# A graph layer's scatter-add: its blocks built by thirds of the nodes, with two PSUM banks and three selection buffers in turn

## What was changed

`A` becomes one array of 98 tiles in thirds of 33, 33 and 32. A build covers one third: one matmul of at most 396 columns into one bank, the two banks in turn, so that it waits for the copy of the build before the last. `R` has three buffers. A period has 42 builds, 14 for each third, spread over all its ticks; the third h of period r is built from tick 14 + 12h after the start of period r-1. Each copy also waits for the one before it (before, a build's own wait implied that). `A` is set to zero in three pieces. Applies run evenly from tick 2 to 35.

```diff
-    HI = (NT + NT // 2 % 2 + 1) // 2 // 2 * 2
-    HIS = ((0, HI), (HI, NT))
+    HI = -(-NT // 3)
+    HIS = ((0, HI), (HI, 2 * HI), (2 * HI, NT))
...
     def build_of(b):
-        return b // (2 * DN), b // DN % 2, b % DN
-
-    NBUILD = 2 * DN * NP
-    build_tick = {b: (PRE - 1) * b // DN for b in range(DN)}
-    for b in range(DN, NBUILD):
-        half, j = b // DN - 1, b % DN
-        build_tick[b] = PRE + HALF * half + 1 + int(1.2 * j)
-    build_at = {p: b for b, p in build_tick.items()}
+        return b // (3 * DN), b // DN % 3, b % DN
+
+    NBUILD = 3 * DN * NP
+    build_at = {}
+    for b in range(NBUILD):
+        r, h, j = build_of(b)
+        p = begins(r - 1) + 14 + TICKS // 3 * h + TICKS // 3 * j // DN
+        build_at[p] = build_at.get(p, []) + [b]
 
     def applies_at(p):
         r, o = (p - PRE) // TICKS, (p - PRE) % TICKS
-        if 0 <= r < NP and 2 <= o < HALF:
-            i, n = o - 2, HALF - 2
-            return r, range(HI * i // n, HI * (i + 1) // n)
-        if 0 <= r < NP and o >= HALF:
-            i, n = o - HALF, HALF
-            return r, range(HI + (NT - HI) * i // n, HI + (NT - HI) * (i + 1) // n)
+        if 0 <= r < NP and o >= 2:
+            i, n = o - 2, TICKS - 2
+            return r, range(NT * i // n, NT * (i + 1) // n)
         return r, range(0)
...
-        psA = ps[:, 2:4, :]
+        psA = [ps[:, 2 + q, :] for q in range(2)]
...
             def build(b):
                 batch, h, j = build_of(b)
-                n = (HIS[h][1] - HIS[h][0]) // 2 * DWIN
+                n = (HIS[h][1] - HIS[h][0]) * DWIN
                 pe.wait_ge(r_set, b + 1)
-                if b:
-                    pe.wait_ge(taken, b)
-                for i in range(2):
-                    last = nc.tensor.matmul(psA[:, i, 0:n], low[:, j, :], R[:, b % 2, i * n:(i + 1) * n],
-                                            start=True, stop=True)
-                last.then_inc(built, 1)
+                if b >= 2:
+                    pe.wait_ge(taken, b - 1)
+                nc.tensor.matmul(psA[b % 2][:, 0:n], low[:, j, :], R[:, b % 3, 0:n],
+                                 start=True, stop=True).then_inc(built, 1)
 
             def apply(r, hi):
-                h = hi >= HI
-                if hi in (0, HI):
-                    pe.wait_ge(taken, 2 * DN * r + DN * (h + 1))
+                h = hi // HI
+                if hi % HI == 0:
+                    pe.wait_ge(taken, 3 * DN * r + DN * (h + 1))
...
             def take_block(b, at):
                 batch, h, j = build_of(b)
                 hi0, hi1 = HIS[h]
-                n = (hi1 - hi0) // 2
+                n = (hi1 - hi0) * DWIN
                 act.wait_ge(built, b + 1)
                 if batch:
-                    act.wait_ge(applied, 2 * batch - 1 + h)
+                    act.wait_ge(applied, 3 * batch - 2 + h)
                 elif j == 0:
-                    act.wait_ge(a_zero, h + 1)
-                nc.scalar.copy(A[:, h, 0:2 * n, ds(at, DWIN)].rearrange("p (b i) c -> p b i c", b=2),
-                               psA[:, :, 0:n * DWIN].rearrange("p b (i c) -> p b i c", c=DWIN)).then_inc(taken, 1)
+                    act.wait_ge(a_zero, 1)
+                    if h:
+                        act.wait_ge(rest_zero, h)
+
+                if j:
+                    act.wait_ge(taken, b)
+                nc.scalar.copy(A[:, hi0:hi1, ds(at, DWIN)],
+                               psA[b % 2][:, 0:n].rearrange("p (i c) -> p i c", c=DWIN)).then_inc(taken, 1)
...
             def ready_block(b):
                 batch, h, j = build_of(b)
                 (hi0, hi1), at = HIS[h], PRE + batch * PER + j
-                if b >= 2:
-                    dve.wait_ge(built, b - 1)
+                if b >= 3:
+                    dve.wait_ge(built, b - 2)
```

More of the change, by code:

```diff
@@ L58, in gnn_kernel @@
     NR0 = 10
-    HI = (NT + NT // 2 % 2 + 1) // 2 // 2 * 2
-    HIS = ((0, HI), (HI, NT))
+    HI = -(-NT // 3)
+    HIS = ((0, HI), (HI, 2 * HI), (2 * HI, NT))
     END = PRE + NP * TICKS + REST
     assert D == P and NT % BATCH == 0 and NB % 2 == 0 and 0 < REST and TAIL and EB * P >= ET
-    assert all((b - a) % 2 == 0 and (b - a) // 2 * DWIN <= 512 for a, b in HIS)
+    assert HI * DWIN <= 512
     def chunk_first(s):
@@ L218, in gnn_kernel @@
         cnt_full = mem[0:1, NPAD:2 * NPAD]
-        blocks = sb("blocks", [P, HI * STRIDE])
-        A = blocks[:, :].bitcast(BF16).rearrange("p (h i c) -> p h i c", h=2, c=STRIDE)
+        blocks = sb("blocks", [P, NT * STRIDE // 2])
+        A = blocks[:, :].bitcast(BF16).rearrange("p (i c) -> p i c", c=STRIDE)
         gh = sb("gh", [P, 4 * CH * (D + WIN)])
@@ L228, in gnn_kernel @@
         acc, cnt = both[:, :, 0, :], both[0:1, :, 1, :]
-        ones_hot = sb("ones_hot", [P, HI * DWIN + DN * P // 2])
-        R = ones_hot[:, 0:HI * DWIN].bitcast(BF16).rearrange("p (q c) -> p q c", q=2)
-        low = ones_hot[:, HI * DWIN:HI * DWIN + DN * P // 2].bitcast(BF16).rearrange("p (j c) -> p j c", j=DN)
+        RW = 3 * HI * DWIN // 2
+        ones_hot = sb("ones_hot", [P, RW + DN * P // 2])
+        R = ones_hot[:, 0:RW].bitcast(BF16).rearrange("p (q c) -> p q c", q=3)
+        low = ones_hot[:, RW:RW + DN * P // 2].bitcast(BF16).rearrange("p (j c) -> p j c", j=DN)
         def lane_buffers(i):
@@ L246, in gnn_kernel @@
         hTb = part(blocks, 2 * BATCH * D, 2, BATCH * P)
-        RB = HI * STRIDE - 2 * BATCH * D
+        RB = NT * STRIDE // 2 - 2 * BATCH * D
         rb = part(blocks, RB, 2, BATCH * D)
@@ L251, in gnn_kernel @@
         off_b = part(blocks, 4 * BATCH * D + ND, NP, DN)
-        past = part(blocks, 4 * BATCH * D + 2 * ND, NP, DN)
-        assert 4 * BATCH * D + 3 * ND <= RB
+        past = part(ones_hot, ND + NS + 1, NP, DN)
+        assert 4 * BATCH * D + 2 * ND <= RB and 2 * ND + NS + 1 <= RW + DN * P // 2
         rel = ones_hot[0:1, 0:ND + NS]
@@ L333, in gnn_kernel @@
         base_sent, prep, pos_made, low_made = sem("base_sent"), sem("prep"), sem("pos_made"), sem("low_made")
-        a_zero = sem("a_zero")
+        a_zero, rest_zero = sem("a_zero"), sem("rest_zero")
         bad_set, bad_summed, flag_set = sem("bad_set"), sem("bad_summed"), sem("flag_set")
@@ L453, in _ @@
                     if start[t] + 20 > start[late] and (t == 0 or start[t - 1] + 20 <= start[late]):
-                        sp.wait_ge(applied, 2 * NP)
+                        sp.wait_ge(applied, 3 * NP)
                         for i in range(late, NT):
@@ L509, in _ @@
             pool.wait_ge(m_r, NB)
-            nc.gpsimd.memset(blocks[:, 0:HI * STRIDE // 2], 0.0).then_inc(a_zero, 1)
+            nc.gpsimd.memset(blocks[:, 0:4 * BATCH * D], 0.0).then_inc(a_zero, 1)
             pool.wait_ge(flag_set, 1)
@@ L682, in apply @@
                     pe.wait_ge(c_low, hi // BATCH + 1)
-                last = nc.tensor.matmul(psD, A[:, int(h), hi - HIS[h][0], 0:DCOL], parts[:, hi, 0:3 * D + 1],
+                last = nc.tensor.matmul(psD, A[:, hi, 0:DCOL], parts[:, hi, 0:3 * D + 1],
                                         start=hi == 0, stop=hi == NT - 1)
-                if hi in (HI - 1, NT - 1):
+                if hi + 1 == HIS[h][1]:
                     last.then_inc(applied, 1)
@@ L728, in _ @@
                         multiply_raw(g)
-                    if p in build_at:
-                        build(build_at[p])
+                    for b in build_at.get(p, ()):
+                        build(b)
                     r, his = applies_at(p)
@@ L913, in _ @@
                             if lane[t] > 1:
-                                act.wait_ge(applied, 2 * NP)
+                                act.wait_ge(applied, 3 * NP)
                             node_h(t, lane[t], turn[t])
@@ L944, in _ @@
                         mid_part(b)
-                    if p in build_at:
-                        batch, h, j = build_of(build_at[p])
+                    for block in build_at.get(p, ()):
+                        batch, h, j = build_of(block)
                         if h == 0 and j == 0:
                             columns = columns_of(batch)
-                        take_block(build_at[p], columns[j])
+                        take_block(block, columns[j])
                     if p in convert_at and b + 1 < NB and not behind:
@@ L1177, in ready_block @@
                     nc.vector.tensor_scalar(low[:, j, :], iota_l[:, :], key_low[:, at:at + 1], None, ALU.is_equal)
-                nc.vector.tensor_scalar(R[:, b % 2, 0:(hi1 - hi0) * DWIN], iota_r[:, hi0 * DWIN:hi1 * DWIN],
+                nc.vector.tensor_scalar(R[:, b % 3, 0:(hi1 - hi0) * DWIN], iota_r[:, hi0 * DWIN:hi1 * DWIN],
                                         key[:, at:at + 1], None, ALU.is_equal).then_inc(r_set, 1)
@@ L1202, in sum_dense @@
             def sum_dense(r):
-                dve.wait_ge(applied, 2 * r + 2)
+                dve.wait_ge(applied, 3 * r + 3)
```

(8 more changed lines are left out.)

## What the kernel has to compute

```python
# x: 12500 x 128; src, dst: 212500 edges, sorted by dst
h = jnp.maximum(_layernorm(x, axis=-1), 0.0)
msg = jax.nn.relu(h[src] @ W1a.T) @ W1b.T
sums = jax.ops.segment_sum(msg, dst, num_segments=12500)
cnt = jax.ops.segment_sum(jnp.ones((E, 1)), dst, num_segments=12500)
agg = layer_norm(sums / jnp.maximum(cnt, 1.0), ln1_g, ln1_b)
fx = layer_norm(h + (h - agg) * w, ln2_g, ln2_b)
out = x + jax.nn.relu(jnp.concatenate([fx, agg], 1) @ W2a.T) @ W2b.T
```

## The kernel as it stood

| what | value |
|---|---|
| three runs | 1729.86 us median (1726.89 to 1734.82) |
| profiled execution, its own time | 1730.5 us |
| its span in the trace | 1728.6 us |
| TensorE matmul busy | 1438.9 us (83%) |
| TensorE weight load busy (overlaps the matmuls) | 1127.4 us (65%) |
| GpSimd busy | 1188.0 us (69%) |
| VectorE busy | 1124.9 us (65%) |
| ScalarE busy | 930.6 us (54%) |
| mean granted TensorE clock | 0.946 of full speed |

### Profiler output for the unedited kernel

One profiled execution on the slowest core, in us unless ns is written; L12 is line 12 of the kernel. 1 busy time (PEld: TensorE's weight loads), 2 busy tenths in 40 slices (PEclk: granted clock), 3 DMA queues, 4 the chain that ended last, 5 costly groups with the idle time before them and its releaser, 6 DMA issues.

```text
span 1728.6 us, 32974 instructions
## 1 busy us (share of the span) xinstructions
PE 1438.9 (83%) x9983; PEld 1127.4 (65%) x9983; DVE 1124.9 (65%) x3947; ACT 930.6 (54%) x1993; POOL 1188.0 (69%) x1224
## 2 busy tenths in 40 slices
PE   4626888889888898888888888988888988888887
PEld 3514666667666676666676666766666766666676
DVE  5788466666666665666666666666666666666664
ACT  4825455555555555555555555555555555555542
POOL 7748777777767676667667676766666676766672
PEclk7955999999999999999999999999999999999996
DMA  8711222222222222222222222222222222222221
GB/s 220 216 28 43 53 57 62 62 61 56 60 55 59 56 58 52 55 53 59 59 53 60 56 57 56 59 53 58 53 57 57 54 58 56 59 56 56 55 57 37
DMA packets 98740, 109.31 MB, mean 63 GB/s; under 512 B 25158, under 2 KB 79162, under 8 KB 98570
## 3 DMA queue, kind: packets, MB, share of 16 engines
q0 software_dynamic: 38816, 79.57, 17.8%
q1 hardware_dynamic: 59754, 27.67, 5.8%
HBM read 94.33 MB, written 12.82 MB: 62 GB/s over the span
## 4 chain that ended last, share of the span: by engine, by line
PE 54%; DVE 16%; ACT 13%; issue 8%; ACTq 4%; POOL 3%; DMA 1%; DVEq 1%; SPq 0%; POOLq 0%
PE ps L683 18%; PE ps L671 16%; ACT blocks L843 9%; PE ps L659 6%; POOL gh L517 3%; ACTq L830 3%; DVE ones_hot L1178 2%; DVE gh L1185 2%; PE ps L630 2%; PE ps L612 2%; ACT nodes L853 1%; DVE nodes L1274 1%; PE ps L631 1%; DVE nodes L1227 1%; PE ps L575 1%
## 5 line engine op out<-in xcount | busy, mean ns | idle before, releaser
L517 POOL DMA_INDIRECT gh<-messages,idx x1149 | 1120.7, 975 | 492.3 <-issue 349.4
L843 ACT CAST blocks<-ps 128x600 f32 (+1 forms) x896 | 612.5, 684 | 537.3 <-PE ps L671 482.1
L683 PE MATMUL ps<-mem,blocks 128*128 128x385 bf16 x3136 | 705.5, 332 | 0.0
L671 PE MATMUL ps<-ones_hot 128*128 128x300 bf16 (+1 forms) x1792 | 383.3, 296 | 196.4 <-ACT blocks L843 121.1
L659 PEld LDWEIGHTS ps<-gh 128*128 128x128 f32 x2426 | 430.2, 199 | 88.6 <-DMA gh<-messages,idx 26.0
L659 PE MATMUL ps<-gh 128*128 128x64 f32 x2426 | 429.9, 261 | 17.1 <-DMA gh<-messages,idx 16.7
L683 PEld LDWEIGHTS ps<-mem,blocks 128*128 128x128 bf16 x3136 | 315.1, 102 | 119.2 <-issue 2.8
L1178 DVE TENSOR_SCALAR ones_hot<-iota_r,key 128x600 bf16<-128x600 f16 (+1 forms) x896 | 329.2, 373 | 16.6 <-PE ps L671 16.1
L671 PEld LDWEIGHTS ps<-ones_hot 128*128 128x128 bf16 x1792 | 133.8, 102 | 280.7 <-DVE ones_hot L1178 173.6
L1199 DVE TENSOR_TENSOR nodes<-nodes,ps 128x128 f32 x203 | 58.6, 288 | 271.5 <-PE ps L659 269.3
L1191 DVE TENSOR_REDUCE hot_sum<-gh 128x64 f32<-128x384 f32 x203 | 160.9, 793 | 0.2
(11 more groups left out here) (194 smaller groups left out, 1588.3 us busy)
## 6 DMA issues: line engine op xcount, KB each, us to landing
gh<-messages,idx POOLq DMA_INDIRECT x1149, 2.5
nodes<-in_x_dram SPq DMA_DIRECT2D x95, 64.0 KB
out_dram<-nodes SPq DMA_DIRECT2D x95, 64.0 KB
mem<-in_x_dram SPq DMA_DIRECT2D x13, 448.0 KB
messages<-mem SPq DMA_DIRECT2D x12, 448.0 KB, 3.6
messages<-blocks SPq DMA_DIRECT2D x2, 448.0 KB, 3.1
mem<-in_x_dram,idx POOLq DMA_INDIRECT x54
gh<-in_src_dram SPq DMA_DIRECT2D x1, 768.0 KB
```

What stands on the lines that cost most here:

```text
L517: return nc.gpsimd.indirect_dma_start(out=gat[:, s % 4, k * D:(k + 1) * D], out_offset=None, in_=table, in_offset=bass.IndirectOffsetOnAxi ...
L671: last = nc.tensor.matmul(psA[:, i, 0:n], low[:, j, :], R[:, b % 2, i * n:(i + 1) * n], start=True, stop=True)
L683: last = nc.tensor.matmul(psD, A[:, int(h), hi - HIS[h][0], 0:DCOL], parts[:, hi, 0:3 * D + 1], start=hi == 0, stop=hi == NT - 1)
L843: nc.scalar.copy(A[:, h, 0:2 * n, ds(at, DWIN)].rearrange("p (b i) c -> p b i c", b=2), psA[:, :, 0:n * DWIN].rearrange("p b (i c) -> p b ...
```

## On the chip

New time over old: 0.9517, so faster.

| | before | after |
|---|---|---|
| median of four runs | 1730.32 us | 1645.24 us (1641.82 to 1652.04) |
| ratio | | 0.9517, 95% interval 0.9484 to 0.955 |
| span of the profiled execution | 1728.6 us | 1640.8 us |
| its TensorE busy / not busy | 1438.9 / 289.7 us | 1413.9 / 226.9 us |
| its GpSimd, VectorE, ScalarE busy | 1188.0, 1124.9, 930.6 us | 1194.3, 1202.2, 977.8 us |

The kernel is faster by 85 us; 65 us were forecast, and the time lies inside the range of 1615 to 1710 us.

What follows compares the result with a forecast made beforehand. The prediction took TensorE to set the pace, waiting for the block build alone from 320 to 1520 us. It summed 1730 - 77 (copy waits) + 12 (added copies) = 1665 us, range 1615 to 1710.

Steps and rivals of the forecast that it cites:

- The bound: From 320 to 1520 us TensorE sets the pace, busy nearly nine tenths, and waits for the block build alone.
- The gain from the copy: TensorE's waits for ScalarE's copy, 115 us of the whole kernel: two thirds come back, -77 us.
- What it gives back: +12 us for ScalarE's added copies and their wait on each other.
- TensorE's own work: TensorE's work stays unchanged, since it streams the same columns, 28 x 588 against 42 x 392.
- The selections: VectorE's selections take 0.25 us by proportion from 0.383 us and stay at some 10.5 us a period.
- GpSimd's room: GpSimd waited 121.0 us for TensorE, 152 us scaled; this leaves room for the gain, but not much more.
- The other side: 14 more copies and selections a period delay ScalarE's and VectorE's node work: 1810 us at worst, likelier 1745; slower: 0.07.
- ScalarE's load of its 14 column offsets: ScalarE's load of its columns once a period stays, one reason not all of the 115 us comes back.

## Looking back

### Why the prediction was right, and which term was too small

The main cause of the 85 us is that TensorE no longer waits for ScalarE's copy of the last block before it builds the next. It had done so for 121.1 us in 227 stalls; after the change it was 44.7 us in 35. With the thirds kept and only this wait put back the kernel took 1959.19 us, and with the old halves kept and only the two banks freed separately it took 1653.65 us, 75 us under the kernel before. With two buffers of selections instead of three the changed kernel took 1638.45 us, so the third buffer has no part in it. The overlap is the cause, shown from both sides. The freed banks are the cleaner side. The 314 us between 1959.19 and 1645.24 us overstate the worth of the overlap under the old placing: 134.7 of the 176.2 us that TensorE waited there for copies from 320 to 1520 us fell on the second of two builds placed in one tick, and the clock was lower too (0.912 in the mean beside 0.947).

- **The bound.** The prediction read from the waits that TensorE set the pace and stood still for the block build alone. Right: the wait for the copy shrank, and a period went from 47.2 to 44.2 us.
- **The gain from the copy.** It took two thirds of 115 us, -77 us. Measured over the whole span: -76.4 us. That this term would be large was reasoned; that it fits within 1 us is luck in part, since no row gave the two thirds, and the wait of the whole kernel was 121.1 and not 115 us.
- **What it gives back.** It took +12 us, for the added copies and their wait on each other. Hardly any of it shows as TensorE's wait: from 320 to 1520 us 28.2 of the 29.4 us for the copy fall on the third build of a period, behind ScalarE's load of its column offsets, and 1.2 us on all others. Other waits rose by 17.7 us instead (selections 61.3 to 73.0, gathers 16.7 to 22.7), and smaller items fell by 4.1 us: +13.6 us. The size was near, the makers were VectorE and the gathers, not ScalarE; so this agreement is luck. All of the wait for gathers, before and after, lies in the first 320 us, not in the steady periods.
- **TensorE's own work.** This is the term that was mis-sized: "I put its own work at no change". Its busy time fell by 25.0 us. It streams the same columns, but each stall also lets the last matmul run out alone. In an unbroken run a build of 396 columns is followed by the next matmul after 0.17 us, while the record of one such matmul lasts about 0.33 us:

```profile
880.03 0.33 PE L668 MATMUL ps<-ones_hot 128*128 128x396 bf16 x1
...
880.20 0.66 PE L679 MATMUL ps<-mem,blocks 128*128 128x385 bf16 x3
```

  The difference, 0.16 us, is hidden by the next matmul where one follows, and is booked as busy where none does. (The profile models the ends of matmuls, so where busy ends and waiting begins is the model's; the time from start to start is not.) The two waits for builds had 335 stalls before and 187 after, 148 fewer; at 0.16 us each that would be an estimated 24 us. But part of the 25.0 us is clock: (1 - 0.946) x 1728.6 = 93.3 us of full-speed time were not granted before and (1 - 0.947) x 1640.8 = 87.0 us after, so some 6 us, which leaves 0.13 us a stall. The kernel with its halves freed by bank runs exactly the matmuls of the kernel before. It had 198 stalls, 137 fewer, and 16.9 us less busy time (1438.9 to 1422.0 us), and with its clock of 0.951 and its span of 1651.5 us 80.9 us were not granted, so some 12 us of the 16.9 are clock and 0.03 us a stall is left. That busy time falls when stalls go is shown, and so is the lost overlap in a single stall; how the 25.0 us divide between stalls and clock stays open. With the measured term the sum is 1730 - 77 + 12 - 25 = 1640 us, beside 1645 us measured. The Trainium skill, in "TensorE: Matmul & The Clock Gate", section "Single matmul latency", gives (398 + N) / 2.4 ns for one matmul at the full clock, 331 ns for 396 columns. The records here have a median of 331 ns too, but as their ends are modelled this is no test of it. The Trainium skill's section "Step-by-step: what each phase is for", of the same page, says that in a stream the drain of one overlaps the fill of the next and each costs about its N cycles. For 396 columns at 2.4 GHz this is an estimated 165 ns, and the trace agrees, with 0.17 us from the build's start to the next one.
- **VectorE.** The selections were put at 0.25 us by proportion; they take 0.33 us, so a period's 42 cost 13.9 us and not 10.5 us. From 600 to 396 columns the time fell only from 383 to 332 ns: most of it is not in the columns. VectorE's busy share went from 65% to 73%, and it is the larger part of what holds TensorE up now.
- **GpSimd's room.** It was said to leave room for this gain but not much more. Its wait for TensorE fell from 142.9 to 32.7 us over the whole span. From 320 to 1520 us it was busy for 892.4 us and idle between gathers, waiting for nothing that the profile shows, for 278.1 us: 1.27 us for each of 923 gathers, so a period's 34 need an estimated 43.1 us, beside 44.2 us that the period takes. No run here tests that bound.
- **The other side.** More copies, more selections and the copies' wait for each other were to delay node work until TensorE waits there. The added work came (ScalarE 47 us, VectorE 77 us more busy), but from 320 to 1520 us TensorE's matmuls waited for anything other than builds for 0.2 us.

Thirds were not idle all the same: a half's 600 columns fill the two banks that builds have, so whole halves can't take turns. Freeing the halves' banks one at a time needs 56 copies a period, thirds 42, and thirds were 8 us better (1645.24 beside 1653.65 us). The intervals of these two ratios overlap a little (up to 0.955, and from 0.9538). But with two buffers of selections thirds took 1638.45 us (0.9456 to 0.9499), timed in the same rounds as the 1653.65 us (0.9538 to 0.9585): 15 us better, with the intervals apart. So that thirds are better is shown for that form; that the smaller number of copies is the reason is not. The Trainium skill, "PSUM — Partial Sum Buffer", section "The four PSUM rules", limits a matmul's output to one bank of 512 fp32 columns; no run here goes beyond it. The Trainium skill's section "PSUM bank collisions raise a hardware error", of the same page, says that two engines may not use one bank on the same partitions at once, even in different columns; no run here shows that, and it is why the turns go by whole banks.

### What to carry to other kernels

When one engine makes and another empties the same buffer, one loop (start of the producer to start of the consumer, the consumer, and the way back) times the number of loops is time that the two need at least. So let the pieces take turns in separate buffers, and first look for turns in what is there: here the two banks of one build could be freed one by one for nearly the whole gain. Splitting the work into smaller pieces adds loops, and two pieces placed side by side wait for a whole loop where there is one buffer: here thirds without turns made the kernel 231 us slower, and the added wait for copies fell on such pairs. And when a wait of TensorE is taken away, count its idle time, the overlap with the matmul before it that each stall loses (up to 0.16 us here), and what the clock gives back.

### What the runs showed of the hardware that was not expected

That ScalarE's load of its 14 column offsets would stay was foreseen; what it costs was not. The wait for the copy that is left comes nearly all from it, at most once a period: from 320 to 1520 us, 28.2 of the 29.4 us fall on the third build of a period, in 18 stalls. This load took 1212 to 3060 ns, 2130 in the median (2220 in the kernel before), and with two banks TensorE can only run two builds ahead of it. The load as the trace of the kernel after has it (ns min/median/max):

```profile
L826 ACTq TENSOR_LOAD <-off_i x32: 1212/2130/3060, 132.3 to 1532.1; - x32
```

One such place in the chain of waits of the kernel after (start us, us, what):

```profile
462.94 2.79 ACTq L826
...
465.90 0.50 ACT blocks L844
466.40 0.14 issue
466.54 0.33 PE ps L668
```

TensorE stood for 2.10 us before that build, and its granted clock fell right after. The windows around it (stretch, its length, busy us and instructions of PE, PEld, DVE, ACT and POOL, granted clock, DMA share, GB/s):

```profile
466.00:470.00 4.00, 3.46 (x16) 2.71 (x17) 0.97 (x4) 2.40 (x7) 3.09 (x4) 0.64 0.17 50
470.00:480.00 10.00, 9.59 (x69) 7.31 (x67) 7.81 (x33) 6.42 (x16) 7.56 (x9) 0.97 0.24 67
480.00:500.00 20.00, 18.43 (x132) 14.30 (x130) 14.87 (x49) 13.08 (x33) 15.13 (x17) 1.00 0.23 64
```

The clock was 0.64 in the 4 us after the stall, so for most of them at the lower of its two levels, 1.2 instead of 2.4 GHz, and a pair of chunk matmuls took 0.53 us where it takes 0.33 us elsewhere. One long stall can cost a second time after it has ended. The figures of a longer stretch fit this, though what lowered the clock there was not tested: with thirds whose builds wait for the last copy, TensorE was busy for 931 of the 1140 us from 320 to 1460 us and was granted 0.94 of the full clock; the kernel before, busy for 1000 of them, had 0.98.
